# Edge stage of a graph layer: gathers 14 steps ahead of the scatters instead of 16

### Which function is being tuned?

```python
h = jnp.maximum(_layernorm(x, axis=-1), 0.0)
# _L0_gnn_ref(h, ...), whose result is added to x:
xn = layernorm(h, g1, b1)
msg = jax.nn.relu(xn[src] + edge_attr)
aggr = jax.ops.segment_sum(msg, dst, num_segments=N)
h1 = (1.0 + eps_gin) * xn + aggr
h1 = jax.nn.relu(h1 @ Wg1 + bg1) @ Wg2 + bg2
h = h + h1
xn2 = layernorm(h, g2, b2)
f = jax.nn.gelu(xn2 @ Wf1 + bf1, approximate=False) @ Wf2 + bf2
return x + (h + f)
```

### What does the change do?

`LEAD` is the number of edge steps whose gathers stand ahead of the first scatter in GpSimd's program. With 16, 64 gathers stand there, and the other 36 follow in pairs behind the scatters of steps 0 to 17. With 14, 56 stand there, and 44 follow in pairs behind the scatters of steps 0 to 21.

```diff
@@ -118,7 +118,7 @@
-        LEAD = 16
+        LEAD = 14
         ER, GR, SR = 4, 16, 12
         SPREAD = 2
```

### Where does the old version spend its time?

The page is one execution under the profiler, slowest core; times in us unless marked ns, Lnnn a source line. Parts: engine busy times, 40 slices in busy tenths (PEclk is TensorE's granted clock), DMA queues, the critical chain, the costliest instruction groups (busy, mean ns, idle before and its releaser), DMA issues.

```text
span 1265.5 us, 23814 instructions
## 1 busy us (share of the span) xinstructions
PE 1077.8 (85%) x5766; PEld 865.7 (68%) x5766; DVE 1056.7 (84%) x5054; ACT 901.8 (71%) x1967; POOL 1083.5 (86%) x1095
## 2 busy tenths in 40 slices
PE   2887845344049999999999999999999999999998
PEld 2777744344037777777777777777777777777775
DVE  4999963436069999999999999999999999999992
ACT  2333321112039999999999999999999999999995
POOL 6767888886659999999999999999999999999995
PEclk8989887666569999999999999999999999999999
DMA  8996443333321222222222222223222223222310
GB/s 307 410 362 137 70 57 50 38 39 31 26 65 61 91 85 92 85 92 84 93 83 94 81 95 80 97 79 98 77 99 77 100 76 101 76 100 77 100 59 34
DMA packets 79309, 125.31 MB, mean 99 GB/s; under 512 B 16333, under 2 KB 30285, under 8 KB 79170
## 3 DMA queue, kind: packets, MB, share of 16 engines
q1 hardware_dynamic: 51776, 104.16, 23.6%
q0 software_dynamic: 17600, 13.12, 7.4%
q10 hardware_dynamic: 9794, 6.50, 1.8%
HBM read 65.29 MB, written 58.46 MB: 98 GB/s over the span
## 4 chain that ended last, share of the span: by engine, by line
PE 70%; POOL 12%; DMA 11%; issue 5%; DVE 1%; ACT 1%; POOLq 0%; SPq 0%; DVEq 0%; ACTq 0%
PE ps_h L904 21%; PE ps_y L919 13%; POOL aggregate_table L375 10%; PE ps_g L965 7%; DMA aggregate_table<-fill_rows 7%; PE ps_zy L886 7%; PE ps_y L914 4%; PE ps_y L916 4%; PE ps_y L915 4%; PE ps_x L886 3%; DMA aggregate_table<-sums,where_i 3%; PE ps_a L950 2%; PE ps_a L951 2%; PE ps_a L952 2%; PE ps_g L962 2%
## 5 line engine op out<-in xcount | busy, mean ns | idle before, releaser
L496 ACT ACTIVATE hT<-ps_h,bf_all 128x512 f32<-128x512 f32 x392 | 270.9, 692 | 1.9 <-PE ps_h L904 1.1
L391 POOL TENSOR_TENSOR hT_lo<-hT,hT_hi 128x512 fp32r<-128x512 f32 x196 | 245.6, 1273 | 3.3 <-ACT hT_hi L501 3.3
L421 POOL TENSOR_SCALAR xn<-x,neg,r 128x128 f32<-128x128 f32 x392 | 197.4, 517 | 20.4 <-POOL r L415 20.4
L408 POOL TENSOR_TENSOR r<-var,neg_half 128x8 f32<-128x8 f32 x98 | 162.1, 1654 | 52.8 <-DVE var L772 52.8
L375 POOL DMA_INDIRECT aggregate_table<-sums,where_i x100 | 160.2, 1602 | 53.5 <-issue 28.1
L919 PE MATMUL ps_y<-hT,wf 128*128 128x512 f32 x392 | 200.4, 593 | 1.3 <-ACT hT L496 1.3
L904 PE MATMUL ps_h<-xT_hi,wf_hi 128*128 128x512 f32 x392 | 170.7, 436 | 0.6 <-DVE xT_lo L755 0.6
L829 DVE SCALAR_TENSOR_TENSOR z<-w,r,tab 128x128 f32<-128x128 f32 x392 | 125.2, 377 | 42.7 <-DMA tab<-aggregate_table 42.0
L904 PE MATMUL ps_h<-xT_hi,wf_lo 128*128 128x512 f32 x392 | 155.3, 396 | 0.0
L904 PE MATMUL ps_h<-xT_lo,wf_hi 128*128 128x512 f32 x392 | 154.6, 394 | 0.0
L501 ACT ACTIVATE hT_hi<-ps_h,bf_all 128x512 fp32r<-128x512 f32 x196 | 134.4, 686 | 0.0
(11 more groups left out here) (125 smaller groups left out, 2715.5 us busy)
## 6 DMA issues: line engine op xcount, KB each, us to landing
aggregate_table<-fill_rows SPq DMA_DIRECT2D x25, 1024.0 KB, 13.0
xn<-x_dram SPq DMA_DIRECT2D x98, 256.0 KB, 3.0
tab<-aggregate_table SPq DMA_DIRECT2D x98, 256.0 KB, 2.8
out_dram<-y SPq DMA_DIRECT2D x98, 256.0 KB, 2.0
attr<-edge_attr_dram ACTq DMA_DIRECT2D x24, 256.0 KB, 3.6
aggregate_table<-sums,where_i POOLq DMA_INDIRECT x100
xs<-x_dram,src_i POOLq DMA_INDIRECT x64, 5.2
wf<-L_gnn_Wf_dram SPq DMA_DIRECT2D x2, 256.0 KB
```

The lines of the kernel that those rows point to most:

```text
L391: nc.gpsimd.tensor_tensor(hT_lo[:, c, :], hT[:, c, :], hT_hi[:, c, :].bitcast(f32), ALU.subtract).then_inc(n_gelu_lo, 1)
L408: nc.gpsimd.tensor_tensor(r12[k][:, :], var12[k][:, :], neg_half[:, :], ALU.pow).then_inc(n_r12, 1)
L421: last_xn2 = nc.gpsimd.tensor_scalar(xn2[g.slot(2)][:, j, :], x2[g.slot(2)][:, j, :], neg3[:, j:j + 1], r3[:, j:j + 1], ALU.add, ALU.mult)
L496: nc.scalar.activation(hT[:, c, :], ps_h[c % 3][:, :], ACT.Gelu, bias=bf1_all[:, c:c + 1]).then_inc(n_gelu, 1)
```

### How fast was the old version?

| | |
|---|---|
| time, median of 3 runs | 1267.41 us (1267.37 to 1267.98) |
| the profiled execution: time, span | 1267.24 us, 1265.5 us |
| POOL busy | 1083.5 us (86%) |
| PE busy | 1077.8 us (85%) |
| scatters, L375 | 160.2 us busy, x100; 53.5 us idle before |
| chain that ended last | PE 70%, POOL 12%, DMA 11%, issue 5% |
| the first scatter, the load of the table | at 95.13 us, at 354.33 us |

### Did it help?

New time over old: 1.0089, so slower.

The kernel with a lead of 14 takes 1279.22 us (median of 6 runs, 1277.22 to 1280.83), the kernel before 1267.7 us (median of 6, 1267.31 to 1268.88). The ratio is 1.0089, 95% interval 1.0079 to 1.01: 11.5 us slower. The profiled execution after took 1279.72 us with a span of 1278.0 us, 12.5 us more than the 1265.5 us of before.

The account below looks back on a forecast made before the run. GpSimd's row of scatters sets the edge stage's end; scatter 18 to 22 grows from 39.60 to 51.7 us, 12.1 us more, less 1.3 us at the fill leaves 10.8 us: 1278.2 us, range 1274.5 to 1281 us.

Parts of the forecast that it names:

- The rival that needed no wait: GpSimd's issue of eight gathers, moved into the row of scatters: 1.3 us each, 10.3 us in all; no chance given.
- The node stage: After the edge stage: it only moves with the edge stage's end; no size of its own given.
- The length of the wait: Ahead of scatter 22: sums 22 done 10.53 us behind the last gather; about 10.3 us of the added time.
- Scatter 21: The same delay, from the gathers behind step 19, just fits into one step, at no cost.
- More steps with gathers: Four steps from scatter 18 with gathers at 10.36 us each; the rest of the 12.1 us beside the wait.
- The release: From the end of sums 22 to the start of scatter 22: 0.12 us.
- The fill: Table fill ahead of scatter 0: 8 x 64 KB less for the DMA engines at 411 GB/s, 1.3 us gained.
- The way that the prediction left open: Sums 22 ready regardless of step 24, fill up to 5 us shorter: 1264 us; faster 0.04, within 0.2% 0.05.

### Why was the prediction right?

The forecast was 1278.2 us, 1274.5 to 1281 us, slower; measured were 1279.22 us.

**The cause.** The main cause is one wait. The sums of step 22 stand, in the programs of VectorE and ScalarE, behind the first stage of step 24, which waits for the last gather; with a lead of 14 that gather is issued directly ahead of scatter 22, so GpSimd sits idle for 11.28 us ahead of scatter 22, and step 21, from scatter 21 to scatter 22, takes 21.12 us instead of 9.63 us. Two runs show it from both sides. With the sums put ahead of that stage, and all gathers left where the change has them, step 21 took 10.16 us and the kernel 1267.54 us. With a lead of 16 and only the last two gathers put behind scatter 21, the kernel took 1278.51 us, nearly all of the loss. The rival that needed no wait, eight gathers' issue at 1.3 us on the path, fell with both runs, and with a lead of 15, where four of the eight cost nothing (1267.81 us against 1268.11 us). The node stage only moved with the end of the scatters, as the prediction said: from the load of the table to the end it took 911.17 us before and 911.60 us after.

**The length of the wait.** The prediction took from the trace of before that sums 22 are done 10.53 us behind the last gather, though the delay cost nothing there. After, it was 10.50 us; with the two late gathers alone 10.22 us (325.36 to 335.58 us), and with a lead of 15, where it was again off the path, 10.52 us. A chain of work that is off the path could be measured here before it came onto it.

**Scatter 21.** The prediction said that the same delay, counted from the gathers behind scatter 19 to the sums of step 21, just fits into one step. It fits: scatter 21 started at 316.67 us with 0.31 us of issue in front of it and no wait. But this was partly luck. The sums were done at 315.65 us, 9.88 us behind the end of those gathers at 305.77 us and not 10.53 us, as VectorE began 1.66 us behind them instead of 2.34 us. That is 0.65 us less than reckoned, and the release, below, took 0.65 us more.

**More steps with gathers.** The prediction reckoned with 10.36 us for a step that has gathers behind its scatter. Steps 18 to 20 took 31.19 us after, 10.40 us each, against 29.97 us before. Two gathers of 1.3 us mostly fill the 2.5 us for which GpSimd would wait for a scatter's landing anyway, so each of these three steps cost only 0.4 us more.

**The release, sized too small.** The prediction gave the scatter 0.12 us from the end of the sums to its start. That number came from a row in which a scatter happened to start 0.12 us after sums it did not need; its real releaser was the landing of the scatter before. Where the sums did release it, 0.77 us passed after the change, and 0.78 us with the two late gathers. From scatter 18 to scatter 22 the forecast was 51.7 us (its terms add up to 51.78 us) and 52.31 us were measured: the release was 0.65 us too small, and the other terms together 0.12 us too large. Behind scatter 22 another 0.87 us came up in the profiled pair that no term of the sum held; what they come of stays open.

**The fill.** The prediction gave 1.3 us back at the fill, 8 x 64 KB at 411 GB/s. Scatter 0 starts 2.25 us earlier in the profiled execution. Over the profiled runs it started at 95.13, 94.31 and 93.89 us with a lead of 16, at 93.54 us with 15, at 92.88 and 92.92 us with 14: means of 94.44 and 92.90 us, 1.5 us apart, so the size was about right, as far as three and two runs tell. The way that the prediction left open for a kernel that is not slower needed two things: sums of step 22 that are ready regardless of step 24, and up to 5 us of the DMA engines' time for the eight gathers. The sums were not ready, and in the first 95 us the packets of the gathers took 11.5% of the 16 engines' time with 64 gathers and 10.0% with 56, which is 1.4 us for eight; no run shows the factor of four from which the 5 us came.

How much of this reaches scatter 1 is not settled. Scatter 1 waits for scatter 0 to land, and in the profiled pair that step took 1.57 us more. But it took 13.97, 13.98 and 14.86 us in three runs with a lead of 16, and 15.54 and 13.62 us in the two with 14, so the longer step isn't shown to come of the change. The windows after, from 92 to 108 us (busy time of PE, PEld, DVE, ACT and POOL with counts, granted clock, mean busy share of the DMA engines, GB/s):

```profile
92.00:96.00 4.00, 2.02 (x13) 1.83 (x13) 3.97 (x17) 1.53 (x5) 2.82 (x2) 0.85 0.33 38
96.00:100.00 4.00, 4.00 (x19) 4.00 (x20) 3.93 (x24) 1.55 (x4) 3.39 (x3) 0.50 0.95 245
100.00:104.00 4.00, 4.00 (x32) 4.00 (x30) 3.97 (x18) 1.37 (x5) 3.01 (x3) 0.80 1.08 352
104.00:108.00 4.00, 4.00 (x37) 4.00 (x38) 3.92 (x23) 1.73 (x4) 0.00 (x0) 1.00 0.60 171
```

From 100 to 104 us, while scatter 0 is to land, the DMA engines are full (1.08), as they were before (1.08, and 1.11 from 104 to 108 us): the same end of the fill that releases the scatter also releases SyncE's loads of weights and of `x`. That these loads hold up the landing is read from the coincidence and was not tried. At scatter 18 of the profiled pair 1.08 us of the 2.25 us were left.

**Landing and profile.** GpSimd's row for the last gather ends at 326.52 us and VectorE starts on its data at 328.86 us, 2.34 us later. The Trainium skill, "Perfetto Trace Analysis", section "DMA Instruction — SWDGE (GPSIMD)", says that the profiler's end for such a DMA is when the descriptors are written, not when the data have moved; the trace agrees with those 2.34 us (2.04 us before). The prediction measured from the end of the gather's row to the end of the sums, so this time was inside its 10.53 us.

### What carries over to other kernels?

A pipeline that calls its stages in the order "newest first" makes the oldest step wait for the newest one's data: how far a load must lead is counted from the newest stage, here two steps ahead of the scatter, plus the time of the stages behind it (10.5 us, about one scatter step). Moving gathers to a later place cost nothing here as long as that slack lasted (a lead of 15, 1267.81 us), and then the whole wait at once (a lead of 14, 1279.22 us); so look at the last step of the loop, not at the mean one. Where the slack is short, let the last steps finish before the next load is waited for: here another order of five calls took the loss away (1267.54 us).

### What did the runs show of the hardware?

Two gathers put behind the four scatter DMAs of a step cost 0.4 us a step (10.40 against 9.99 us over steps 18 to 20), though each is a row of about 1.0 to 1.4 us on GpSimd with 0.30 us between rows. They stand in time in which GpSimd would wait for the landing: from the end of a step's last scatter row to the next scatter passed 2.5 to 2.8 us without gathers and, from step 7 on, 2.9 to 3.3 us with two. A whole step took 9.6 to 10.4 us without gathers and 10.1 to 10.6 us with two.

From the end of the ScalarE row that a scatter waited for to the start of the scatter's row passed 0.77 us after the change, 0.78 us with the two late gathers and 0.73 us at the last scatter with the sums put first. In the chain that ended last, 0.69 to 0.73 us of this stand as issue, and so do 0.69 us behind the landing of a scatter in the kernel before.
